# GpSimd issues the transfers of the middle and low bf16 parts in four attention stages

**Profiler page.** The page is one execution under the profiler, slowest core; times in us unless marked ns, Lnnn a source line. Parts: engine busy times, 40 slices in busy tenths (PEclk is TensorE's granted clock), DMA queues, the critical chain, the costliest instruction groups (busy, mean ns, idle before and its releaser), DMA issues. The chain is left out here.

```text
span 2816.3 us, 38883 instructions
## 1 busy us (share of the span) xinstructions
PE 2384.3 (85%) x13600; PEld 1851.4 (66%) x13600; DVE 1041.1 (37%) x2407; ACT 723.3 (26%) x1600; POOL 574.3 (20%) x690
## 2 busy tenths in 40 slices
PE   5999899994889999993897379999958998997773
PEld 3565788883778888882554268898845654555552
DVE  5554423334441111115554312222245544554243
ACT  1444211111222222220445111111113442552000
POOL 5310311221022011114210410000023113112342
PEclk9999799997879999996899589999978998997897
DMA  6853345556035555546574212113036526751465
GB/s 143 181 83 58 131 165 191 197 198 180 30 126 193 187 194 194 191 143 120 95 120 102 107 41 102 67 66 112 23 83 74 69 28 100 110 92 54 133 181 156
DMA packets 182851, 339.41 MB, mean 121 GB/s; under 512 B 20864, under 2 KB 155689, under 8 KB 172098
## 3 DMA queue, kind: packets, MB, share of 16 engines
q1 hardware_dynamic: 167618, 304.50, 42.1%
q0 software_dynamic: 15104, 33.19, 3.2%
HBM read 222.67 MB, written 71.62 MB: 104 GB/s over the span
## 5 line engine op out<-in xcount | busy, mean ns | idle before, releaser
L1479 PE MATMUL L2f_pU<-L2f_tileT,L2f_weights 128*128 128x256 f32 (+1 forms) x1536 | 283.8, 346 | 0.8 <-DVE L2f_tileT L1657 0.8
L1479 PEld LDWEIGHTS L2f_pU<-L2f_tileT,L2f_weights 128*128 128x128 f32 x1536 | 254.4, 192 | 28.0 <-DVE L2f_tileT L1657 1.2
L1492 PE MATMUL L1f_pY<-L1f_weights,L1f_hidden 128*128 128x256 f32 x1024 | 226.3, 380 | 0.0
L1492 PEld LDWEIGHTS L1f_pY<-L1f_weights,L1f_hidden 128*128 128x128 f32 x1024 | 193.1, 190 | 24.8
L1790 ACT ACTIVATE L1f_hidden<-L1f_pU,L1f_weights 128x256 f32<-128x256 f32 x256 | 107.3, 470 | 347.4 <-PE L1f_pU L1479 347.4
L1784 ACT ACTIVATE L2f_gate<-L2f_pU 128x256 f32<-128x256 f32 (+1 forms) x192 | 66.8, 348 | 414.9 <-PE L2f_pU L1479 414.9
L1479 PE MATMUL L1f_pU<-L1f_tileT,L1f_weights 128*128 128x256 f32 x768 | 169.7, 380 | 0.0
L1479 PEld LDWEIGHTS L1f_pU<-L1f_tileT,L1f_weights 128*128 128x128 f32 x768 | 146.2, 190 | 19.5
L1670 DVE TENSOR_TENSOR L2f_hidden<-L2f_gate,L2f_pU 128x256 f32<-128x256 f32 (+1 forms) x192 | 72.4, 377 | 204.4 <-ACT L2f_gate L1784 204.2
L1492 PE MATMUL L2f_pY<-L2f_weights,L2f_hidden 128*128 128x256 f32 x640 | 142.1, 380 | 0.0
L1492 PEld LDWEIGHTS L2f_pY<-L2f_weights,L2f_hidden 128*128 128x128 f32 x640 | 120.0, 190 | 15.0
(11 more groups left out here) (622 smaller groups left out, 4406.3 us busy)
## 6 DMA issues: line engine op xcount, KB each, us to landing
L1f_weights<-in_L1f_w SPq DMA_DIRECT2D x32, 2052.0 KB, 8.3
L0f_weights<-in_L0f_w SPq DMA_DIRECT2D x40, 1152.0 KB
L2f_weights<-in_L2f_w SPq DMA_DIRECT2D x8, 3072.0 KB, 10.3
L3f_weights<-in_L3f_w SPq DMA_DIRECT2D x40, 384.0 KB, 3.2
L0f_xs<-pad SPq DMA_DIRECT2D x16, 387.0 KB, 9.3
L0f_x_tile<-L0f_xs SPq DMA_DIRECT2D x24, 258.0 KB, 4.7
L1f_xs<-pad SPq DMA_DIRECT2D x1, 6192.0 KB, 25.5
L1f_x_tile<-L1f_xs SPq DMA_DIRECT2D x24, 258.0 KB, 7.5
```

The lines of the kernel that those rows point to most:

```text
L1479: last = nc.tensor.matmul(bank[:, half, 0:nt * P], wt[wpar][:, at:at + P], src, start=(c == 0), stop=(c == KC - 1))
L1492: last = nc.tensor.matmul(pY[par][:, t, :], hid[par][:, blk, t * P:(t + 1) * P], wt[wpar][:, f.up + blk * D:f.up + (blk + 1) * D], start=( ...
```

**Timings so far.**

| what | value |
| --- | --- |
| median of 3 runs | 2812.54 us (2808.93 to 2824.76) |
| the profiled execution, its own time | 2818.02 us, span 2816.3 us |
| PE busy | 2384.3 us (85%) |
| PEld busy | 1851.4 us (66%) |
| DVE busy | 1041.1 us (37%) |
| ACT busy | 723.3 us (26%) |
| POOL busy | 574.3 us (20%) |
| q1 hardware_dynamic, share of 16 engines | 42.1% |
| q0 software_dynamic, share of 16 engines | 3.2% |
| idle of TensorE before the score matmuls (L590) put down to "issue" | 70.4 us in 63 gaps |

**Reference program.**

```python
q = (query @ Wq.T).reshape(n, q_len, H, D)      # D = 16, H = 16
k = (keys @ Wk.T).reshape(n, -1, H, D)
v = (values @ Wv.T).reshape(n, -1, H, D)
energy = jnp.einsum('nqhd,nkhd->nhqk', q, k)
energy = jnp.where(mask == 0, jnp.float32(-1e+20), energy)
attn = jax.nn.softmax(energy / np.sqrt(D), axis=3)
out = jnp.einsum('nhqk,nkhd->nqhd', attn, v).reshape(n, q_len, E)
return out @ Wo.T + bo
```

**Modification.** SyncE issues only the three copies of the high part of q and of k. The three copies of middle and low parts are issued by GpSimd, right behind the instructions that make these parts: two of the middle part, a wait for the low part, one of the low part. They are counted on a semaphore of their own (`low_stacked`), which TensorE and GpSimd wait for as well. GpSimd waits for `t_ready` before it issues, from the fourth block on; SyncE does so as before. ScalarE waits for the transfers of the high part alone before it writes that part again.

```diff
     stacked = [[sem(f"{n}_stacked{i}") for i in range(BUF)] for n in "qk"]
+    low_stacked = [[sem(f"{n}_low_stacked{i}") for i in range(BUF)] for n in "qk"]
...
+    ORDER = ((0, 0, 0, 1, 1, 2), (0, 1, 2, 0, 1, 0))
...
-                order = (0, 1, 2, 0, 1, 0) if x else (0, 0, 0, 1, 1, 2)
-                for part, made in enumerate((high[x], mid[x], low[x])):
-                    sp.wait_ge(made, b + 1)
-                    for r in range(NPROD):
-                        if order[r] == part:
-                            sp.dma_start(to[r * DH:(r + 1) * DH, :, :], parts[x][b % 2][:, part, :, :])\
-                              .then_inc(done, 16)
+                sp.wait_ge(high[x], b + 1)
+                for r in range(NPROD):
+                    if ORDER[x][r] == 0:
+                        sp.dma_start(to[r * DH:(r + 1) * DH, :, :], parts[x][b % 2][:, 0, :, :]).then_inc(done, 16)
...
                 if b >= 2:
-                    gp.wait_ge(stacked[x][(b - 2) % BUF], (STACK + 16 * (mask_row and x)) * ((b - 2) // BUF + 1))
+                    gp.wait_ge(stacked[x][(b - 2) % BUF], (48 + 16 * (mask_row and x)) * ((b - 2) // BUF + 1))
+                    gp.wait_ge(low_stacked[x][(b - 2) % BUF], 48 * ((b - 2) // BUF + 1))
                 nc.gpsimd.tensor_copy(out[:, 1, :, :], left).then_inc(mid[x], 1)
                 gp.wait_ge(mid[x], b + 1)
                 nc.gpsimd.tensor_tensor(out[:, 2, :, :], left, out[:, 1, :, :], ALU.subtract).then_inc(low[x], 1)
+                if b >= BUF:
+                    gp.wait_ge(t_ready, SLOTS * (b - BUF + 1))
+                to = (q6, k6)[x][b % BUF]
+                for part in (1, 2):
+                    if part == 2:
+                        gp.wait_ge(low[x], b + 1)
+                    for r in range(NPROD):
+                        if ORDER[x][r] == part:
+                            gp.dma_start(to[r * DH:(r + 1) * DH, :, :], out[:, part, :, :])\
+                              .then_inc(low_stacked[x][b % BUF], 16)
...
                     for x in range(2):
-                        pe.wait_ge(stacked[x][b % BUF], (STACK + 16 * (mask_row and x)) * (b // BUF + 1))
+                        pe.wait_ge(stacked[x][b % BUF], (48 + 16 * (mask_row and x)) * (b // BUF + 1))
+                        pe.wait_ge(low_stacked[x][b % BUF], 48 * (b // BUF + 1))
...
-                    act.wait_ge(stacked[x][(b - 2) % BUF], (STACK + 16 * (mask_row and x)) * ((b - 2) // BUF + 1))
+                    act.wait_ge(stacked[x][(b - 2) % BUF], (48 + 16 * (mask_row and x)) * ((b - 2) // BUF + 1))
```

**Predicted.** TensorE was taken to set the pace in the attention stages, waiting at block starts for the stacked parts. Saving 0.6 us at each of 24 starts, 14 us in all, gave 2812.5 - 14 = 2798 us, range 2760 to 2848.

**Outcome.** The kernel now needs 1.6% more time.

The changed kernel took 2861.3 us (2856.61 to 2867.16) where the kernel before took 2815.97 us in the same measurements: ratio 1.016, 95% interval 1.0124 to 1.0197, so 1.2% to 2.0% slower. The profiled execution has a span of 2854.9 us, 38.6 us over the 2816.3 us of before.

A forecast was written before the change was run, and what follows sets the result against it.

The forecast's parts named there:

- The stack's landing is on the path of block starts: Attention block starts: TensorE waits for the stacked parts, in up to 24 starts, six in each of four stages.
- the stall of about 2 us: TensorE's idle time before a block's first score matmul, 1.94 us; taken to bound the gain near 48 us.
- The transfer engines have a backlog, so earlier issuing is worth little: At block starts: queue 97.8% busy, k transfers land in 6.9 us, the 12 transfers remain; issuing is only part.
- 0.6 us for each block start: Estimated saving at each of 24 attention block starts, 14 us in all.
- The term of 14 us saved: Whole forecast saving over the four attention stages: 0.6 us at each of 24 block starts.
- GpSimd needs about 1 us for an issue: GpSimd's copies at a block start: about 1 us an issue, nearest row 972 ns, so issuing ends at 1411.4 us.
- The strongest way to slower: GpSimd issues of 1.5 us, fills ahead of its last: stack lands some 2 us later at 20 starts, 2852 us.
- The loads that start near 1408 instead of 1412 us share the engines with the last parts of k: Block start: buffer fills issued earlier share the engines with k's last parts; no separate size given.
- What a late stack costs: In the slower case, the stack landing some 2 us later at 20 block starts gives 2852 us.

**Why the prediction was wrong.**

The prediction was 2798 us, range 2760 to 2848, for a kernel that took 2861 us where the kernel before took 2816 us. The main cause of the slowdown: SyncE's queue had kept the order "copies first, then everything else". With the last copies in GpSimd's queue, everything else (weights for later layers, DRAM fills, contexts, masks) went to the transfer engines beside them, and in two of the four stages the stack of a block landed later. Between 2480 and 2484 us of the changed kernel, for example, SyncE's queue moved 0.94 MB of such loads while the last 0.13 MB of GpSimd's copies were still on their way, and TensorE then stood idle until 2484.81 us. With those loads held back until k's copies had landed, and GpSimd still issuing, the kernel took 2831.0 us instead of 2861.3 us, which is 30 of the 45 us lost; with all copies on SyncE but the loads put ahead of k's, it took 2868.5 us. The same hold-back in the kernel before changed nothing (ratio 1.001, 0.9998 to 1.0022).

- **The stack's landing is on the path of block starts.** Right: where it came later, TensorE idled and the stage grew. But the stall of about 2 us, read in layer 2 and counted for all 24 block starts (near 48 us), stood in layer 2 alone. Before the change TensorE waited there 1.7 to 3.8 us at each start. In layer 0 it waited once, 0.75 us. In layer 3 only the first of the six starts had a long wait (2.45 us in the first attention, 3.8 us in the second); the others had at most 0.55 and 1.05 us. That is 26.5 us in all.
- **The transfer engines have a backlog, so earlier issuing is worth little.** Right in kind, but 0.6 us for each block start was still too much. In the first attention of layer 3, with nothing else in flight, scores start 15 us after the first copy is issued, before and after, though issuing takes 5.2 us instead of 7.7 us. In layer 2 the mask row was issued earlier and landed 10.0 instead of 7.2 us later. The term of 14 us saved measured as about nothing: those two stages, which did not lose, changed by +0.7 and -0.9 us. With only q's lower parts moved to GpSimd the four stages together were 5.6 us shorter (one profile each), but the kernel was not. The Trainium skill, "DMA: Bandwidth & Descriptors", section "Issuing engines are not separate DMA queues", says that issuing on several engines only saves time on the issuing sequencer; these rows agree: the issuing ended 3 us earlier in layer 2, and the scores started at the same time behind the first issue (15.05 and 15.08 us).
- **GpSimd needs about 1 us for an issue.** Too high: 0.53 us. Its last issue ended 5.35 us behind the first where the prediction had 7.8 us, and nothing landed earlier for it. The strongest way to slower, priced at 2852 us, was near the measured time by luck: its condition, issues of 1.5 us, did not come. Its other half, loads ahead of the last copies, did.
- **The loads that start near 1408 instead of 1412 us share the engines with the last parts of k.** This step failed: it was named and given no price of its own in the sum. It was looked at in layer 2 alone, where the scores after the change still start about 15 us after the first issue. In the second attention of layer 3 it was 14.7 to 15.3 us before and 15.7 to 16.9 us after, and in layer 0, where 1920 KB of weights follow the copies in two blocks, TensorE waited 6.7 us at one block start instead of 0.75 us. The Trainium skill, "DMA: Bandwidth & Descriptors", section "Queues, rings and completion order", says that a transfer engine takes turns between the queues it has work for, packet by packet. The trace agrees as far as it goes: between 2480 and 2484 us SyncE's queue moved 945 packets and GpSimd's 60; in what order is not shown.
- **What a late stack costs was taken as its own delay.** It costs more. A wait of 2.68 us in place of 1.05 us was followed by a granted clock of 0.51 (near 1.2 GHz) instead of 1.00, and the block of layer 3 took 29.4 us instead of 25.0 us: 1.6 us more of waiting, 4.4 us in all. The prediction did not count the clock.
- **GpSimd's other work was left out.** For a 4 KB load in layer 0 that GpSimd issues behind its copies the engine stood 12.2 instead of 3.7 us; TensorE waited 5.5 us for the maxima that GpSimd had to split next. With SyncE's other loads held back this was 8.0 us and 2.6 us.

Not settled: 14 us remain with the loads held back (ratio 1.003 to 1.0066 over the kernel before). The profiled execution is 10.1 us longer, 3.8 us of it inside the four stages and 6.3 us before, between and behind them. TensorE's waits before the first scores of the four stages add up to 17.9 us there and to 12.6 us in the kernel before, so most of the 6.3 us may lie where stages start. With only q's lower parts on GpSimd the kernel took 2821.3 us, 4 us over before. That splits and issues now alternate on GpSimd while a stage starts may be a reason; no run isolated it. Why the stacks of layer 2, with fills of its own behind them, did not land later is open as well.

**What to carry to other kernels.**

A queue is also a priority: ask what stood behind the transfers that are moved to another queue, because it will now run beside them. Where the engines that move the data are busy throughout, a second issuer brought next to nothing here; look at time to landing, not at the time of issuing. And read every stage: the layer in which the timeline was read showed no loss at all, while two others lost 17 and 14 us.

**What the runs showed of the hardware that was not expected.**

- A 128 KB copy from SBUF to SBUF costs GpSimd 0.53 us to issue, SyncE about 0.61 us.
- Twelve such copies took 15 us from first issue to use, by one queue or by two.
- In layer 2 before the change (1403 to 1419 us, queue 97.8% busy) most slices of 0.4 us with copies show 100 to 156 GB/s, and the last four, when the fills run, 261 to 352 GB/s: the busy share alone does not tell how much is moved.
- TensorE's granted clock fell to about half behind an idle time of 2.68 us, and behind 2.27 us with the loads put ahead of k, for more than 4 us in each case. Behind 1.05 us it stayed at 1.00. In between the length of the wait alone does not tell: it stayed at 1.00 behind 1.94 us in layer 2 before the change (windows from 1414 to 1426 us), and fell to 0.60 behind 1.78 us in layer 3 after it.
